# Experts in 48 units on a ring of three banks, and new emission weights, in a pipelined tower on one core

**Profile.** One profiled execution on the slowest core, in us unless ns is written; L12 is line 12 of the kernel. 1 busy time (PEld: TensorE's weight loads), 2 busy tenths in 40 slices (PEclk: granted clock), 3 DMA queues, 4 the chain that ended last, 5 costly groups with the idle time before them and its releaser, 6 DMA issues. The chain is left out here.

```text
span 14912.0 us, 128845 instructions
## 1 busy us (share of the span) xinstructions
PE 9637.9 (65%) x33792; PEld 6047.2 (41%) x33792; DVE 9267.7 (62%) x34408; ACT 2813.9 (19%) x4228; POOL 8170.2 (55%) x8204
## 2 busy tenths in 40 slices
PE   5754564776568764788647775687647786454176
PEld 3432332554245542454325542454424543233154
DVE  2166684767666675666846676666756668566523
ACT  1111111222122211221112221222112211111021
POOL 0027774665656654765546656566547655577700
PEclk6575566556665566555665556555665557555556
DMA  0012222221222212221122212222122211232210
GB/s 16 3 34 55 58 55 66 68 61 39 61 64 60 57 36 61 67 58 53 40 66 67 61 37 60 64 61 58 36 61 67 58 53 44 70 73 64 54 38 9
DMA packets 839542, 787.85 MB, mean 53 GB/s; under 512 B 627218, under 2 KB 672115, under 8 KB 838724
## 3 DMA queue, kind: packets, MB, share of 16 engines
q0 software_dynamic: 262400, 537.92, 14.2%
q1 hardware_dynamic: 576358, 241.20, 6.9%
HBM read 688.05 MB, written 90.49 MB: 52 GB/s over the span
## 5 line engine op out<-in xcount | busy, mean ns | idle before, releaser
L1646 POOL DMA_INDIRECT rows<-in_k_table,gidx x8192 | 8161.6, 996 | 5997.9 <-issue 2328.0
L1770 DVE SCALAR_TENSOR_TENSOR acc<-rows,wnow,acc 128x128 f32<-128x128 f32 x7168 | 2062.6, 347 | 923.8 <-DMA rows<-in_k_table,gidx 656.5
L726 PE MATMUL psum<-kT,qT 64*128 64x512 f32 (+10 forms) x2880 | 1658.3, 840 | 669.0 <-DVE part_max L828 606.2
L828 DVE CUSTOM_DVE_ANT_0 probs<-psum,strip 128x512 f32<-128x512 f32 (+5 forms) x1440 | 755.3, 543 | 1711.0 <-PE psum L726 1702.1
L739 PE MATMUL psum<-sb_c_ident,probs 128*128 128x128 f32 (+1 forms) x4320 | 1069.3, 379 | 260.0 <-ACT probs L787 197.4
L411 PE MATMUL psum<-front_xT,w 64*85 64x512 f32 (+1 forms) x1536 | 1006.4, 820 | 254.8 <-DVE hid L1283 100.1
L739 PEld LDWEIGHTS psum<-sb_c_ident,probs 128*128 128x128 f32 (+1 forms) x4320 | 680.8, 207 | 1061.7 <-issue 676.3
L798 ACT COPY turned_probs<-psum 128x512 f32<-128x512 f32 (+3 forms) x1152 | 550.4, 478 | 2875.9 <-PE psum L739 2874.6
L753 PE MATMUL psum<-v_h,turned_probs 128*128 128x65 f32 x4608 | 972.8, 374 | 88.7 <-DVE y_h L858 86.8
L753 PEld LDWEIGHTS psum<-v_h,turned_probs 128*128 128x128 f32 x4608 | 955.4, 300 | 114.1 <-issue 78.5
L726 PEld LDWEIGHTS psum<-kT,qT 64*128 64x128 f32 (+3 forms) x2880 | 439.5, 253 | 1199.1 <-DVE part_max L828 1023.6
(11 more groups left out here) (441 smaller groups left out, 14114.1 us busy)
## 6 DMA issues: line engine op xcount, KB each, us to landing
rows<-in_k_table,gidx POOLq DMA_INDIRECT x8192
dram_kv<-kv_tile SPq DMA_DIRECT2D x64, 512.0 KB
q_h<-dram_q SPq DMA_DIRECT2D x128, 256.0 KB
k_h<-dram_kv SPq DMA_DIRECT2D x128, 256.0 KB
dram_qpk<-qpkT SPq DMA_DIRECT2D x32, 576.0 KB
qt<-dram_qpk SPq DMA_DIRECT2D x72, 256.0 KB
dram_y<-y_h SPq DMA_DIRECT2D x64, 288.0 KB, 2.9
y_all<-dram_y SPq DMA_DIRECT2D x8, 2304.0 KB, 11.2
```

Of the source, the lines that this page charges most:

```text
L726: nc.tensor.matmul(psum[0:rows, r:r + b - a], qT[part, tile(t)], kT[part, a:b], start=True, stop=True).then_inc(*scored.up())
L828: nc.vector.tensor_tensor_reduce(hb.probs[p % 2][0:rows, a:b], psum[0:rows, r:r + b - a], mask, 1.0, LOWEST, ALU.add, ALU.max, accum_out=h ...
L1646: nc.gpsimd.indirect_dma_start(out=row(n, k), out_offset=None, in_=io["k_table"], in_offset=bass.IndirectOffsetOnAxis(ap=gidx[:, t % 2, h, ...
L1770: ins = nc.vector.scalar_tensor_tensor(acc[:, k % 2], row(n, k), w, acc[:, k % 2], ALU.mult, ALU.add)
```

**Timings so far.**

| | us |
|---|---|
| median of 2 timed runs | 14901.4 (14877.4 to 14925.4) |
| profiled execution, time | 14913.8 |
| its span | 14912.0 |
| TensorE busy | 9637.9 (65%) |
| TensorE weight loads | 6047.2 (41%) |
| VectorE busy | 9267.7 (62%) |
| ScalarE busy | 2813.9 (19%) |
| GpSimd busy | 8170.2 (55%) |
| mean granted TensorE clock | 0.583 |

**Computes.**

```python
def _rmsnorm(v, w):
    return v * jax.lax.rsqrt(jnp.mean(v * v, axis=-1, keepdims=True) + EPS_RMS) * w
...
# for every expert e, h the normed tokens, combine the router's weights
y = (silu(h @ w1[e].T) * (h @ w3[e].T)) @ w2[e].T
out = out + combine[:, e:e + 1] * y
```

**Patch.** The expert stage is written anew. Gate and up weights share one tile, gate on partitions 0 to 63 and up on 64 to 127, and a copy of the transposed tokens is put on the upper partitions. The 1152 columns are taken in three pieces of 384, so that there are 48 units of a gate and an up product, and their results and the output products go round three PSUM banks. `hid` holds two experts instead of one, and the output product of an expert is issued after the second unit of the next one. Beside that, the weights by which the lanes are merged change, the middle lane's step costs too, and the last row's product of the middle lane comes two steps later.

```diff
--- before.py
+++ after.py
@@ -1218,85 +1218,143 @@
             buf, R, arena = front_buf, front.base, front.arena
             x_tok, xT, rt_w = buf.x_tok, buf.xT, buf.rt_w
             mark = arena.at
-            w1, w3 = arena.take("w1", [C, 2, 2 * HID0]), arena.take("w3", [C, 2, 2 * HID0])
+            W, UNITS = NP // 3, 6 * NE
+            w13 = arena.take("w13", [P, 2, 2 * HID0])
             w2 = arena.take("w2", [HB, 2, 4, C])
-            gate, hid = arena.take("gate", [HB, NP]), arena.take("hid", [HB, 2, NP])
+            xT_high = arena.take("xT_high", [P, NP])
+            gate, hid = arena.take("gate", [HB, 3, W]), arena.take("hid", [HB, 4, NP])
             part = arena.take("part", [P, NT, C])
-            weights_in0, weights_in1, gate_in, up_in, gated, hid_out, expert_out, weighed, added = front.signals(
-                "weights_in0", "weights_in1", "gate_in", "up_in", "gated", "hid_out", "expert_out", "e_weighed", "e_added")
+            (weights_in0, weights_in1, copied, gate_in, up_in, gated, hid_out, expert_out, weighed, added) = front.signals(
+                "weights_in0", "weights_in1", "x_copied", "gate_in", "up_in", "gated", "hid_out", "expert_out",
+                "e_weighed", "e_added")
             weights_in = (weights_in0, weights_in1)
+            uses = []
+            for u in range(UNITS):
+                uses += [("gate", u), ("up", u)]
+                if u % 6 == 1 and u >= 6:
+                    uses += [("most", u // 6 - 1), ("last", u // 6 - 1)]
+            uses += [("most", NE - 1), ("last", NE - 1)]
+            place = {use: k for k, use in enumerate(uses)}
+
+            def bank(kind, n):
+                return R + place[kind, n] % 3 * 512
+
+            def wait_free(pe, kind, n):
+
+                if place[kind, n] < 3:
+                    return
+                what, m = uses[place[kind, n] - 3]
+                if what == "gate":
+                    pe.wait_ge(*gated(m + 1))
+                elif what == "up":
+                    pe.wait_ge(*hid_out(m + 1))
+                else:
+                    pe.wait_ge(*weighed(2 * m + (1 if what == "most" else 2)))
+
+            def outs_after(u):
+                return u // 6 - 1 if u % 6 == 1 and u >= 6 else None
 
             def sync(sp):
                 for pair in range(4):
                     s = pair % 2
                     if pair >= 2:
-                        sp.wait_ge(*expert_out(2 * pair - 2))
-                    for dst, src in ((w1, "f_w1"), (w3, "f_w3")):
-                        sp.dma_start(dst[:, s], io[src][:, 2 * pair * HID0:2 * (pair + 1) * HID0]
+                        sp.wait_ge(*expert_out(4 * pair - 4))
+                    for r, src in enumerate(("f_w1", "f_w3")):
+                        sp.dma_start(w13[r * C:(r + 1) * C, s], io[src][:, 2 * pair * HID0:2 * (pair + 1) * HID0]
                                      ).then_inc(*weights_in[s].up(16))
                     sp.dma_start(w2[:, s], io["f_w2"][:, 4 * pair:4 * pair + 4]).then_inc(*weights_in[s].up(16))
-                    for _ in range(10 if pair >= 1 else 0):
+                    for _ in range(16 if pair == 1 else 14 if pair == 2 else 0):
                         yield 0.0
 
             def tensor(pe):
-                for i in range(16):
-                    pair, s = i // 4, (i // 4) % 2
-                    if i % 4 == 0:
-                        pe.wait_ge(*weights_in[s](48 * (pair // 2 + 1)))
-                    w = slice((i % 4) * HB, (i % 4 + 1) * HB)
-                    if i >= 1 and i % 2 == 0:
-                        pe.wait_ge(*weighed(i // 2))
-                    elif i >= 1:
-                        pe.wait_ge(*hid_out(i))
-                    columns(R, HB, [(w1[:, s, w], xT[0:C])]).then_inc(*gate_in.up())
+
+                def outs(e):
+
+                    pe.wait_ge(*hid_out(6 * e + 6))
+                    s = e // 2 % 2
+                    wait_free(pe, "most", e)
+                    for t in range(NT):
+                        if t == NT - 1:
+                            last.then_inc(*expert_out.up())
+                            wait_free(pe, "last", e)
+                            o = psum[0:1, bank("last", e):bank("last", e) + C]
+                        else:
+                            o = psum[:, bank("most", e) + t * C:bank("most", e) + (t + 1) * C]
+                        for j in range(2):
+                            last = nc.tensor.matmul(o, hid[:, e % 2 * 2 + j, t * P:min((t + 1) * P, N_TOK)],
+                                                    w2[:, s, e % 2 * 2 + j, :], start=(j == 0), stop=(j == 1))
+                    last.then_inc(*expert_out.up())
+
+                pe.wait_ge(*copied(1))
+                for u in range(UNITS):
+                    i, c = u // 3, u % 3
+                    s = i // 4 % 2
+                    if u % 12 == 0:
+                        pe.wait_ge(*weights_in[s](48 * (i // 8 + 1)))
+                    w, x = slice(i % 4 * HB, (i % 4 + 1) * HB), slice(c * W, (c + 1) * W)
+                    wait_free(pe, "gate", u)
+                    wait_free(pe, "up", u)
+                    for r, kind, xs, into in ((0, "gate", xT, gate_in), (1, "up", xT_high, up_in)):
+                        o = psum[0:HB, bank(kind, u):bank(kind, u) + W]
+                        nc.tensor.matmul(o, w13[r * C:(r + 1) * C, s, w], xs[r * C:(r + 1) * C, x],
+                                         start=True, stop=True).then_inc(*into.up())
+                    if outs_after(u) is not None:
+                        outs(outs_after(u))
+                        yield 2.0
                     yield 1.5
-                    pe.wait_ge(*gated(i + 1))
-                    columns(R, HB, [(w3[:, s, w], xT[0:C])]).then_inc(*up_in.up())
-                    yield 1.5
-                    if i % 2 == 1:
-                        pe.wait_ge(*hid_out(i + 1))
-                        for t in range(NT):
-                            o = psum[:, R + t * C:R + (t + 1) * C]
-                            for j in range(2):
-                                last = nc.tensor.matmul(o, hid[:, j, t * P:(t + 1) * P], w2[:, s, i % 4 - 1 + j, :],
-                                                        start=(j == 0), stop=(j == 1))
-                        last.then_inc(*expert_out.up())
-                        yield 2.0
+                outs(NE - 1)
+                yield 2.0
 
             def scalar(act):
-                for i in range(16):
-                    act.wait_ge(*gate_in(i + 1))
-                    if i >= 1:
-                        act.wait_ge(*hid_out(i))
-                    nc.scalar.activation(gate[:], psum[0:HB, R:R + NP], ACT.Silu).then_inc(*gated.up())
-                    yield 1.5
+                nc.scalar.copy(xT_high[C:P, :], xT[0:C, :]).then_inc(*copied.up())
+                for u in range(UNITS):
+                    act.wait_ge(*gate_in(u + 1))
+                    if u >= 3:
+                        act.wait_ge(*hid_out(u - 2))
+                    nc.scalar.activation(gate[:, u % 3], psum[0:HB, bank("gate", u):bank("gate", u) + W],
+                                         ACT.Silu).then_inc(*gated.up())
+                    if outs_after(u) is not None:
+                        yield 0.0
                     yield 0.0
-                    if i % 2 == 1:
+
+            def vector(dve):
+
+                def outs(e):
+
+                    if e:
+                        dve.wait_ge(*added(2 * e))
+                    dve.wait_ge(*expert_out(2 * e + 1))
+                    m = bank("most", e)
+                    nc.vector.tensor_tensor(part[:, 0:NT - 1], psum[:, m:m + 512].rearrange("p (t c) -> p t c", c=C),
+                                            rt_w[:, 0:NT - 1, e:e + 1].broadcast_to([P, NT - 1, C]),
+                                            ALU.mult).then_inc(*weighed.up())
+                    dve.wait_ge(*expert_out(2 * e + 2))
+                    m = bank("last", e)
+                    nc.vector.tensor_scalar(part[0:1, NT - 1], psum[0:1, m:m + C], rt_w[0:1, NT - 1, e:e + 1], None,
+                                            ALU.mult).then_inc(*weighed.up())
+                    dve.wait_ge(*weighed(2 * e + 1))
+                    nc.vector.tensor_tensor(x_tok[:, 0:NT - 1], x_tok[:, 0:NT - 1], part[:, 0:NT - 1],
+                                            ALU.add).then_inc(*added.up())
+                    dve.wait_ge(*weighed(2 * e + 2))
+                    nc.vector.tensor_tensor(x_tok[0:1, NT - 1], x_tok[0:1, NT - 1], part[0:1, NT - 1],
+                                            ALU.add).then_inc(*added.up())
+
+                for u in range(UNITS):
+                    e, i, c = u // 6, u // 3, u % 3
+                    dve.wait_ge(*gated(u + 1))
+                    dve.wait_ge(*up_in(u + 1))
+                    if u % 6 == 0 and e >= 2:
+                        dve.wait_ge(*expert_out(2 * e - 2))
```

(59 more changed lines are left out.)

**Estimate beforehand.** The gather lane's about 1420 us was taken as the floor of a full pass, with 320 us above it. Savings of 6 x 95 + 60 = 630 us gave 14,270 us, range 13,850 to 14,700.

**Effect.** Faster: a run takes 3.6% less time than it did.

The changed kernel takes 14371.0 us (14369.8 to 14372.3) against 14901.4 before: a ratio of 0.9644, with a 95% interval of 0.9577 to 0.9711. The profiled execution spans 14368.0 us, 544 less than the 14912.0 of before.

A forecast was written before the change was run, and what follows sets the result against it.

The forecast's parts named there:

- The weights: In full passes, new merge weights carry gathers earlier and back work later, filling the stretch of lone gathers: 80 us a pass.
- the tail: End of a full pass, where gathers run alone for about 100 us; most of it taken back, 80 us a pass.
- The experts in a full pass: Expert stage in full passes: other lanes already fill TensorE there, so hiding Silu and multiply gives only 15 us.
- The experts in the front-only pass: Expert stage in the front-only pass: Silu and multiply hide behind products, halves may stream side by side; 60 us.
- The way to the other side: In-order queues put finer experts' waits first, back lane becomes a tail: 60 us more a pass, 15,260 us; slower 0.08.

**Why the prediction was right, and which terms were off.**

The main cause has two halves of about the same size. In a two-by-two comparison, the new expert stage with the old weights saved 255 us and the new weights with the old expert stage 275 us, and both together 530 us of 14901.4. So about half of the time was saved because the three lanes now end a full pass together, and half because the expert stage is shorter, in full passes mostly since its gate and up products run side by side. The weights include here the gather lane's step costs and the later place of the last row's product.

**The weights: mechanism right, size 80 us a full pass forecast, 50 measured.** The prediction said that the gathers ran alone for the last 100 us of a full pass, and that the new weights would carry gathers earlier and back work later and so give most of these 100 us back. The gathers ran alone because the merge gave the three lanes unequal sums of step costs times weights (1438 front, 1237 back and 1583 gather; now 1508, 1517 and 1521). Now the lanes end together: the last stores of the three lanes now lie within 9 us of each other (5599.9 to 5608.5 us in one pass), where the back lane had been done some 270 us and the front lane 100 us before the last gathers. With the old expert stage kept, the new weights alone took a full pass from 1735.9 to 1685.4 us. That the sums do it, not the single weights, is shown by a run of the new expert stage with the old weights multiplied by one factor for each lane (1.10 front, 1.28 back): 1702.7 to 1624.3 us a full pass, so 78 us, which is what was forecast for the tail. (The last row's product moved in that run as well; no run moves it alone.) The new weights give 30 us of that back, since they also shift weight between the steps of a lane. With the front lane's old proportions, and its sum unchanged, the kernel took 14271.2 us instead of 14371.0, and a full pass 1637.6 us instead of 1654.5. So the mis-sized term is the 80 us: it took the weights to move whole lanes against each other, and nothing for where the work inside a lane comes to meet that of the others. Which stage is to blame was not found.

**The experts in a full pass: 15 us forecast, 31 to 33 measured.** The prediction held that other lanes fill TensorE there, so that freed time is worth little. It is worth more. With the up products moved back to the gate products' half of the array, and the ring of three banks kept, TensorE was busy 86 us more in a full pass (67 in these products, the rest in others, at a lower granted clock), and the pass took 1682.4 us instead of 1654.5. So 28 us of 86 reach the end of the pass, and only some 3 us are left for the ring (1685.4 us with the old stage and the new weights). The mis-sized term is the worth of TensorE time in a stretch in which it is busy 83% of the time (290 of 350 us, from 5000 to 5350 us before the change).

**The experts in the front-only pass: 60 us forecast, 80 measured.** Here the parts trade places: with the products on one half the pass took 883 us, against 861 in the changed kernel and 942 before. The ring and the finer units give 59 us, the two halves 21. The expert stage has the pass to itself there, and it was a chain of waits: VectorE waited 154 us before its multiplies, and 82 after.

**A term left out.** The pass with front and gather lanes alone became 25 us longer (1424 to 1449 us). 17 of these came with the new weights alone and 5 with the new experts alone. The prediction gave this pass nothing, without a reason, and the cause stays open. The two passes without a front lane, which it left as they were, stayed within 1 us of 1416 and 715 us.

**The sum.** 6 x 95 + 60 = 630 us were forecast; the profiled execution shows 6 x 81.4 + 80 - 25 = 543, and the timed runs 530. The weights gave about 180 us less than forecast (6 x 30), the experts about 120 more (6 x 16 to 18, and 20). That the total came as near as 100 us is partly luck: two wrong sizes with opposite signs.

**The way to the other side did not cost time.** It held that the finer experts' waits would stand ahead of other lanes' work, and that the back lane would become a tail of its own. The new stage has more steps (48 Silu steps for 16 in each front lane, and 100 loads of activation tables before them for 51 over the execution, 1.28 us each), yet ScalarE is busy only 21% of the span, and no full pass became longer in any of the six runs. A stretch without gathers does end the pass now: in one pass read the last of its 1024 transfers of rows starts at 5516.6 us and the back lane's store at 5608.5, and with the old weights scaled to equal sums at 5447.0 and 5538.7. TensorE and VectorE are each busy for over half of it; whether it can be shortened was not tried.

**What to carry to other kernels.**

Where several programs are merged into in-order queues, first look at the end of a pass: which of them still runs alone, and for how long. Scaling each program by one factor until they end together gave back 78 us of a tail of 104 us with gathers alone here; tune the proportions inside a program only after that, one at a time, since moving them cost 30 us a pass. Two products with a depth of 64 can be put on the two halves of the partitions, and in a stretch shared with other work, expect a part of the freed TensorE time back (28 of 86 us here), not all and not nothing.

The Trainium skill, in "Perfetto Trace Analysis", section "Optimization Strategy", says that interleaving stretches with different limits may help besides tuning each of them. The runs here agree: a full pass with the tail spread over it took 1624.3 us instead of 1702.7.

**What the runs showed of the hardware.**

Two float32 products of 64 rows, 85 columns of weights and 384 streamed columns, on the two halves of the partitions, leave four records, two by two at the same time, and were over in 1.58 us in one unit of a full pass of the changed kernel (4911.41 to 4912.99). With both on one half, the timeline of TensorE in the front-only pass has 16 records in a row (the granted clock was 0.50, the lower of its two levels, in either stretch):

```profile
690.17 10.50 PE L1299 MATMUL psum<-front_xT,w 64*85 64x384 f32 x16 [0.43 <-DVE part L1328]
```

That is 0.66 us each, 2.6 us for four, since a record overlaps the next one. The Trainium skill, in "TensorEngine Tiling (Array Packing)", section "Theoretical Speedup", gives up to 2x for a depth of 64. The trace agrees: over the execution these products kept TensorE busy for 1036 us on one half and for 524 us on the two.
